# Products of k and v on four 32-column tiles in plain float32, without a split of the transposed units

### Which function is being tuned?

```python
qkv = einsum('bchw,oc->bohw', x, w_qkv)                 # 768 channels: heads of 8 for q, k, v
agg = grouped 1x1 conv(depthwise 5x5 conv(qkv))         # a second set of q, k, v
t = concatenate([qkv, agg]).reshape(B, 64, 24, H * W)   # 32 + 32 heads of width 8
q, k, v = relu(t[:, :, :8]), relu(t[:, :, 8:16]), t[:, :, 16:]
v = concatenate([v, ones_like(v[:, :, :1])], axis=2)
vk = einsum('bhen,bhdn->bhed', v, k)                    # sum over the 4096 pixels
out = einsum('bhed,bhdn->bhen', vk, q)
out = out[:, :, :-1] / (out[:, :, -1:] + EPS)
y = batchnorm(einsum('bchw,oc->bohw', out, w_proj))
return x + y
```

### Which lines change?

The kept v is laid out in four groups of 32 channels, each followed by a column of ones. For each 128 pixels there are four plain float32 matmuls, each with 32 columns of k on its own 32 columns of the array and 33 moving columns of v, in place of the two float32r matmuls. The transposed units are no longer split: ScalarE reads the even ones and VectorE the odd ones, k and v in one operation each. The mask that keeps the diagonal heads shrinks to four heads.

```diff
-        kh = m.sb("kh", [P, 4, 2, P], F32R)
-        kl = m.sb("kl", [P, 4, 2, P], F32R)
-        vt = m.sb("vt", [P, 4, 2, 2 * P + 2], F32R)
-        vk_m = m.sb("vk_m", [P, DIM, 2 * HT])
+        kt_u = m.sb("kt_unit", [P, 4, 2, P])
+        vt_u = m.sb("vt_unit", [P, 4, 2, 4, G32 + 1])
+        vk_m = m.sb("vk_m", [P, DIM, 4])
+        mask4 = m.sb("headmask4", [P, 4])
...
-                def chunk_hi(b, half):
-                    for u in range(UNITS):
+                def chunk_even(b, half):
+                    for u in range(0, UNITS, 2):
                         k = (b * KT + half) * UNITS + u
-                        act.wait_ge(s_tp, k + 1)
+                        act.wait_ge(s_tp, k + 5)
                         act.wait_ge(s_vk, k + 1)
...
-                        nc.scalar.activation(kh[:, n], k_t, ACT.Relu)
-                        nc.scalar.activation(vt[:, n, :, P:2 * P], v_t, ACT.Copy).then_inc(s_th, 1)
+                        nc.scalar.activation(kt_u[:, n], k_t, ACT.Relu)
+                        nc.scalar.activation(vt_u[:, n, :, :, 0:G32], v_t.rearrange("p a (c e) -> p a c e", c=4),
+                                             ACT.Copy).then_inc(s_un[0], 1)
...
-                def chunk_lo(b, half):
-                    for u in range(UNITS):
-                        dve.wait_ge(s_th, (b * KT + half) * UNITS + u + 1)
+                def chunk_odd(b, half):
+                    for u in range(1, UNITS, 2):
+                        k = (b * KT + half) * UNITS + u
+                        dve.wait_ge(s_tp, k + 5)
+
+                        dve.wait_ge(s_vk, k + 1)
...
-                        nc.vector.scalar_tensor_tensor(kl[:, n], k_t, 0.0, kh[:, n].bitcast(F32),
-                                                       ALU.max, ALU.subtract)
-                        nc.vector.tensor_tensor(vt[:, n, :, 0:P], v_t, vt[:, n, :, P:2 * P].bitcast(F32),
-                                                ALU.subtract).then_inc(s_tl, 1)
+                        nc.vector.tensor_scalar_max(kt_u[:, n], k_t, 0.0)
+                        nc.vector.tensor_copy(vt_u[:, n, :, :, 0:G32], v_t.rearrange("p a (c e) -> p a c e", c=4)
+                                              ).then_inc(s_un[1], 1)
...
                 def transposes(b, half, u):
-                    pe.wait_ge(s_tl, (b * KT + half) * UNITS + u + 1)
+                    pe.wait_ge(s_un[u % 2], (b * KT + half) * (UNITS // 2) + u // 2 + 1)
...
-                    pe.wait_ge(s_tl, (b * KT + half) * UNITS + u + 5)
+                    pe.wait_ge(s_un[u % 2], (b * KT + half) * (UNITS // 2) + u // 2 + 3)
                     for t in range(2):
-
-                        v = vt[:, slot(half, u), t]
-                        nc.tensor.matmul(ps_vk[half][:, 0:2 * P + 2], kh[:, slot(half, u), t], v,
-                                         start=(u == 0 and t == 0), stop=False)
-                        last = nc.tensor.matmul(ps_vk[half][:, P:2 * P + 2], kl[:, slot(half, u), t], v[:, P:],
-                                                start=False, stop=(u == UNITS - 1 and t == 1))
+                        for c in range(4):
+                            last = nc.tensor.matmul(ps_vk[half][c * G32:(c + 1) * G32, 0:G32 + 1],
+                                                    kt_u[:, slot(half, u), t, c * G32:(c + 1) * G32],
+                                                    vt_u[:, slot(half, u), t, c],
+                                                    start=(u == 0 and t == 0), stop=(u == UNITS - 1 and t == 1))
                     last.then_inc(s_vk, 1)
```

More of the change, by code:

```diff
@@ L262, in phase1_qkv @@
     NT = TILES * NBK
+    G32 = 4 * DIM
     UNITS = STG // (2 * P)
@@ L289, in phase1_qkv @@
         s_tp = m.sem("unit_transposed")
-        s_th = m.sem("unit_hi_made")
-        s_tl = m.sem("unit_lo_made")
+        s_un = [m.sem("even_unit_read"), m.sem("odd_unit_read")]
+        s_m4 = m.sem("headmask4_made")
         s_vk = m.sem("unit_vk_made")
@@ L381, in body @@
                         if j > 0:
-                            act.wait_ge(s_tl, (b * KT + half) * UNITS + 4)
+                            act.wait_ge(s_tp, (b * KT + half) * UNITS + 4)
                         else:
@@ L396, in body @@
                         if j == PARTS - 1:
-                            chunk_hi(b, half)
-                def chunk_hi(b, half):
-                    for u in range(UNITS):
+                            chunk_even(b, half)
+                def chunk_even(b, half):
+                    for u in range(0, UNITS, 2):
                         k = (b * KT + half) * UNITS + u
-                        act.wait_ge(s_tp, k + 1)
+                        act.wait_ge(s_tp, k + 5)
                         act.wait_ge(s_vk, k + 1)
@@ L424, in split_lo @@
                                                 x_target(xh, kt, yo).bitcast(F32), ALU.subtract).then_inc(s_xl, 1)
-                nc.gpsimd.memset(vt[:, :, :, 2 * P:].bitcast(F32), 1.0).then_inc(s_zero, 1)
+                nc.gpsimd.memset(vt_u[:, :, :, :, G32:].rearrange("p n a c e -> p (n a c) e"), 1.0).then_inc(s_zero, 1)
                 for j in range(PARTS):
@@ L463, in body @@
                         if j == PARTS - 1:
-                            chunk_lo(b, half)
+                            chunk_odd(b, half)
                             if half < KT - 1:
@@ L486, in read_vk @@
                     nc.vector.tensor_tensor(
[L487 to L490, removed]
+                        vk_m[:], ps_vk[half][:, 0:G32].rearrange("p (h e) -> p e h", e=DIM),
+                        mask4[:].rearrange("p (e h) -> p e h", e=1).broadcast_to([P, DIM, 4]),
                         ALU.mult).then_inc(s_m, 1)
                     nc.vector.tensor_copy(keep["vk"][:, b, half, DIM:],
-                                          ps_vk[half][:, 2 * P:2 * P + 1]).then_inc(s_acc, 1)
+                                          ps_vk[half][:, G32:G32 + 1]).then_inc(s_acc, 1)
                     dve.wait_ge(s_m, b * KT + half + 1)
                     nc.vector.tensor_reduce(keep["vk"][:, b, half, 0:DIM], vk_m[:], AX_X, ALU.add)
+                nc.vector.tensor_reduce(mask4[:], keep["headmask"][:].rearrange("p (c h) -> p h c", c=4),
+                                        AX_X, ALU.add).then_inc(s_m4, 1)
+                dve.wait_ge(s_m4, 1)
                 dve.sem_inc(s_ev[1], 1)
                 dve.sem_inc(s_q, NBK)
-                dve.sem_inc(s_tl, 4)
+                for i in range(2):
+                    dve.sem_inc(s_un[i], 2)
                 dve.sem_inc(s_acc, KT)
@@ L586, in _ @@
                 pe.sem_inc(s_vk, 4)
+                pe.sem_inc(s_tp, 4)
                 tile_banks(0, 0, range(AHEAD))
```

### Where does the old version spend its time?

One profiled execution on the slowest core, in us unless ns is written; L12 is line 12 of the kernel. 1 busy time (PEld: TensorE's weight loads), 2 busy tenths in 40 slices (PEclk: granted clock), 3 DMA queues, 4 the chain that ended last, 5 costly groups with the idle time before them and its releaser, 6 DMA issues. The chain is left out here.

```text
span 5513.5 us, 91121 instructions
## 1 busy us (share of the span) xinstructions
PE 5308.2 (96%) x27988; PEld 4246.5 (77%) x27988; DVE 3090.8 (56%) x5653; ACT 2073.4 (38%) x3718; POOL 2236.9 (41%) x1832
## 2 busy tenths in 40 slices
PE   7999999999998999999999999999999989999998
PEld 5887888888887787887887878878888766666666
DVE  5554544544545444454454544544445468888887
ACT  4445544544542222222222222222222235545454
POOL 2212212211312444444444444444444436666666
PEclk9999999999999999999999999999999999999999
DMA  5545555555543444434434344344443456776764
GB/s 227 224 201 218 224 213 213 216 226 213 212 201 138 132 124 120 133 116 129 128 114 134 121 127 128 115 131 126 122 129 118 123 197 256 267 273 259 276 259 191
DMA packets 390192, 975.19 MB, mean 177 GB/s; under 512 B 20288, under 2 KB 283296, under 8 KB 361376
## 3 DMA queue, kind: packets, MB, share of 16 engines
q1 hardware_dynamic: 318720, 905.93, 45.6%
q10 hardware_dynamic: 71424, 68.66, 3.9%
HBM read 542.94 MB, written 431.58 MB: 177 GB/s over the span
## 5 line engine op out<-in xcount | busy, mean ns | idle before, releaser
L711 POOL TENSOR_TENSOR grid_lo<-grid_in,grid_hi 128x578 fp32r<-128x578 f32 x768 | 1021.5, 1330 | 1496.7 <-DVE grid_hi L746 1496.7
L895 PE MATMUL ps_conv<-grid_hi,band_hi 128*128 128x512 f32 x3072 | 1294.0, 421 | 17.9 <-POOL grid_lo L711 17.9
L895 PE MATMUL ps_conv<-grid_lo,band_hi 128*128 128x512 f32 x3072 | 1259.2, 410 | 0.0
L895 PE MATMUL ps_conv<-grid_hi,band_lo 128*128 128x512 f32 x3072 | 1253.7, 408 | 0.0
L423 POOL TENSOR_TENSOR xl<-xraw,xh 128x1024 fp32r<-128x1024 f32 x120 | 346.7, 2948 | 1219.6 <-ACT xh L374 1219.6
L832 ACT ACTIVATE kv_agg<-ps_conv 128x512 f32<-128x512 f32 x512 | 306.7, 599 | 1315.5 <-PE ps_conv L895 1315.5
L895 PEld LDWEIGHTS ps_conv<-grid_lo,band_hi 128*128 128x128 f32 x3072 | 582.3, 190 | 171.5
L895 PEld LDWEIGHTS ps_conv<-grid_hi,band_hi 128*128 128x128 f32 x3072 | 583.2, 190 | 159.3 <-issue 18.0
L895 PEld LDWEIGHTS ps_conv<-grid_hi,band_lo 128*128 128x128 f32 x3072 | 585.7, 191 | 143.3
L531 PE MATMUL ps_qkv<-xh,wq_hi 128*128 128x512 f32 x1536 | 613.5, 399 | 81.8 <-ACT stage_v L389 61.7
L531 PE MATMUL ps_qkv<-xl,wq_hi 128*128 128x512 f32 x1536 | 603.6, 393 | 0.0
(11 more groups left out here) (122 smaller groups left out, 9300.0 us busy)
## 6 DMA issues: line engine op xcount, KB each, us to landing
grid_in<-grid SPq DMA_DIRECT2D x384, 578.0 KB, 4.0
q_raw<-relu_q SPq DMA_DIRECT2D x80, 1024.0 KB, 9.4
grid<-stage_q SPq DMA_DIRECT2D x32, 2312.0 KB, 6.9
grid<-stage_k SPq DMA_DIRECT2D x32, 2312.0 KB, 6.9
grid<-stage_v SPq DMA_DIRECT2D x32, 2312.0 KB, 7.0
xraw<-in_x SPq DMA_DIRECT2D x32, 2048.0 KB, 10.5
relu_q<-qbuf SPq DMA_DIRECT2D x32, 2048.0 KB, 11.1
relu_q<-q_agg ACTq DMA_DIRECT2D x256, 256.0 KB, 2.4
```

Of the source, the lines that this page charges most:

```text
L711: nc.gpsimd.tensor_tensor(gl[s % RING][:].rearrange("p b y x -> p (b y x)"), xin[c % RING][:, 2 * half:2 * half + 2].rearrange("p b y x -> ...
L895: last = nc.tensor.matmul(ps_c[s % RING][:], w, mv, start=(k == 0), stop=(k == 11))
```

### What were the times without the change?

| what | value |
|---|---|
| median time of three runs | 5517.12 us |
| time of the profiled execution | 5515.23 us |
| its span | 5513.5 us |
| stretch of the first stage, 78 to 1710 us | 1632 us, TensorE busy 1553.72 us, VectorE 801.71 us, ScalarE 818.86 us |
| one chunk with its neighbours, 284 to 304 us | 20 us, TensorE busy 20.00 us, VectorE 13.93 us, ScalarE 12.48 us |
| granted TensorE clock, 284 to 304 us | 1.00 |
| wait of the products for VectorE's lo part (line 479), whole first stage | 13.4 us |

### What happened to the run time?

Run time went up by 1.2%.

The kernel after takes 5583.16 us (5581.87 to 5584.36, four runs), the kernel before 5518.03 us in the same comparison. The ratio is 1.0117, with a 95% interval of 1.01 to 1.0135: the change makes the kernel 65 us slower, where 87 us less were forecast.

The account below looks back on a forecast made before the run. TensorE was taken to bound the first stage by transposes plus products: products and changes 0.32 us in place of 0.50 us, the 0.18 us saving cut to 0.15 us, over 576 units 87 us, giving 5430 us (5370 to 5540).

Parts of the forecast that it names:

- TensorE sets the pace of a chunk, and the two readers fall away from it.: First-stage chunks: TensorE sets the pace by transposes plus products; ScalarE and VectorE need some 0.4 us per unit.
- The transposes stay at 0.36 us and two groups of products cost 0.22 us.: First-stage unit: four transposes unchanged; each group of products streams 0.06 us plus 0.05 us of weight loads and issue.
- Changing between tiled and full-width work costs 0.1 us per unit.: TensorE in each first-stage unit: 0.1 us for these changes, from 0.97 minus 0.88 us in the third stage.
- 87 us in all.: All 576 first-stage units: 0.15 us saved on each, cut from 0.18 us (about 104 us), nearly all on the path.
- The other side would come from a fixed time of each small matmul.: Sixteen weight loads and matmuls per unit at 0.045 us each: 0.72 for 0.50 us, about 5644 us; slower 0.20.

### Why was the prediction wrong?

The main cause of the slowdown is the jump back of TensorE's loop over the images, for which the prediction had no term. Of the 153 us between the 5430 us forecast and the 5583.16 us measured, 109 us are this jump; the other 44 us are a gain that came out at half its size. The change puts 864 more weight loads and matmuls per image into that loop, since a plain float32 matmul is two records of weight load and matmul, and there are eight per unit where there were four float32r matmuls of one record each. At each of the 14 jumps back TensorE then stood still for 6.4 us, 89.4 us in all, while instructions were brought: 136 packets during the loop, none in the kernel before. With the loop written out on TensorE, and nothing else changed, the new kernel took 5474.17 us in place of 5583.16 us. The length alone does it: the kernel before with 864 idle instructions in its loop (2102 in all) had pauses of 5.6 to 6.6 us, with 288 (1526) it had none; the new kernel with products left out still paused at 1760 instructions and no longer at 1504 (5444.18 us).

The Trainium skill bears on this, in "Runtime: NRT & Kernel Launch", section "Instruction fetch mechanics": TensorE keeps 128 KiB of instructions, 2048 of them, filled in blocks of 16 KiB, and a taken branch whose target is outside the current window of two blocks waits for a fetch by DMA. The trace agrees with the blocks, 2.80 MB in 171 packets being 16.4 KB each, and with the stall. It does not agree with the window of two blocks, by estimate 512 instructions at the section's 256 per block: a body of 1526 jumped back without a pause. Nor could all 2048 be used, since 1760 were already too many. The measurement decides. Why the step lies below 2048 stays open; the loop brought 29 packets more than the same body written out (171 against 142), two per jump, but what they held is not shown.

The steps of the prediction, one by one:

- "TensorE sets the pace of a chunk, and the two readers fall away from it." Right. Half the reads cost the same time each (425 and 386 ns), both readers waited for transposes, and with the same reads, but the products of two units put together and then the transposes of two, the pace went from 0.85 to 0.705 us per unit.
- "The transposes stay at 0.36 us and two groups of products cost 0.22 us." Right for the products: sixteen more records add 0.12 us. From the first transpose to the next products, however, it was 0.58 us, with the change back in it.
- "Changing between tiled and full-width work costs 0.1 us per unit." This term was mis-sized. It was taken from 0.97 minus 0.88 us in the third stage, which is at best one of the two changes. Measured by halving their number, a change there and back costs 0.29 us, and so the unit stayed at 0.85 us where about 0.71 us was reckoned. With these changes halved and the loop written out the kernel took 5423.21 us; that this is close to the forecast 5430 us is chance, for it is another kernel than the one forecast.
- "87 us in all." With the loop written out, and so without the pauses, 45 us were gained (5518.9 to 5474.17 us), and little of it by the pace of the units (0.86 to 0.85 us, 576 times). Some 28 us come from the ends of the chunks: from the last transposes to the first matmul that follows it was 2.66 us before (302.38 to 305.04) and is 1.77 us after (316.28 to 318.05), and there are 32 chunks; this is an estimate from one of them.
- "The other side would come from a fixed time of each small matmul." The direction was there, the mechanism not: sixteen records run in about 0.13 us. What they cost lies in the stream of instructions. This is the step that failed: the prediction put the longer loop body at nothing, without a reason, and it cost 109 us. It did not look there, although the profile shows that a plain float32 matmul is two pairs of records, and lists the queue that brings instructions.

Two things make a jump dearer. The granted clock fell from 1.00 to 0.50 (2.4 to 1.2 GHz) during the pause and stayed there for 4.4 us after TensorE had work again, with matmuls 0.43 us apart in place of 0.23 us: some 2 us per jump. And the pause fell into the load of x, which kept the DMA engines full: with that load issued later the pauses were 3.9 us in place of 6.4 us and the kernel took 5550.29 us.

### What carries over to other kernels?

Before a matmul in a long loop is cut into small tiles or changed to plain float32, count the instructions of the engine's loop body: here a body of 1526 turned without a pause, and one of 1760 or more cost 5.6 to 7 us per jump back (3.6 to 4.2 us while the DMA engines were idle), and some 2 us more by the clock. Idle time released by "issue" at the first instruction of a turn, as often as the loop jumps back, and a grown count of instruction packets are the marks of it; writing out the loop took it away here, and so did a shorter body. When small tiled matmuls alternate with full-width ones, put several units of each together: the change there and back cost 0.29 us, more than the 0.13 us of the sixteen records of products themselves.

### What did the hardware show that was not expected?

- The step between a loop body that is kept and one that is brought again lies between 1526 and 1760 instructions; beyond it queue 8 brought 9.3 packets per jump at 1760 ((155 - 25) / 14, with the 25 of the kernel before) and 10.4 at 2080 ((171 - 25) / 14). Written out, the body of 2080 took 8.4 per image ((142 - 25) / 14). So a jump brought the whole body and some two packets more, and not only what exceeds the limit.
- The written-out loop brings nearly as many packets (142) without a pause at any border. Four waits on "issue" of 0.6 to 1.4 us stand inside later chunks (1200 to 1510 us), and with the units in pairs six of 0.7 to 1.9 us: here instructions in a straight line were nearly always brought in time.
- A full stop of 3.7 us (152.6 to 156.3 us, with the load of x issued later) let the granted clock fall to 0.50.
- One wait instruction more per matmul was free (5520.18 us); with three (six waits in the program) the matmuls of 512 columns started 0.34 us apart in place of 0.23 us.
- Matmul records of 33 columns on four column tiles start about 9 ns after each other (48 in 0.63 us, one lasting 0.20 us). The Trainium skill, "TensorE: Matmul & The Clock Gate", section "Wait — 56ns, not 53.3ns?", gives 25 ns as the least distance of starts; over four tiles side by side the trace shows less. For each tile alone it would be some 36 ns on average, four times 9 (an estimate), so whether the least distance holds within a tile is not shown.
